# Two attentions of a ViT tower: maxima, centring, keys, values, weighing and normalisation in another issue order

## The diff under test

Nothing is computed differently; only the order of issue changes, in three places:

- VectorE, last attention: `image_centre(0)` is issued ahead of the last block of keys, `image_values(0)` behind `image_max(1)` and `image_centre(1)`, and `image_max(4)` and `image_max(6)` ahead of `image_normalise(0)` and `image_normalise(1)`.
- TensorE, first attention: `pair_weigh(2)` is issued ahead of the first group's output projection.
- TensorE, last attention: `image_scores(1)` is issued ahead of `image_values(0)`, and `image_scores(2)` ahead of `image_values(1)`.

```diff
@@ VectorE, last attention
             dve.wait_ge(loaded["ffn_v_bias"], 16 * 2)
             image_max(0)
+            image_centre(0)
             take_keys(1, TOKENS, "ffn_k_b", range(KC + 1, GROUPS * KC))
-            image_centre(0)
-            image_values(0)
             image_max(1)
             image_centre(1)
+            image_values(0)
             image_max(2)
             image_centre(2)
             image_values(1)
             image_max(3)
             image_sums(0)
             image_centre(3)
+            image_max(4)
             image_normalise(0)
-            image_max(4)
             image_centre(4)
             image_values(2)
             image_max(5)
             image_sums(1)
             image_centre(5)
+            image_max(6)
             image_normalise(1)
-            image_max(6)
             image_centre(6)
             image_values(3)
             image_max(7)
@@ TensorE, first attention
             pair_scores(3)
             pair_weigh(1)
             pair_transposes(2)
+            pair_weigh(2)
             pe.wait_ge(o_done, GI)
             pe.wait_ge(v_taken, 8)
             project_pairs(0, 0)
             project_pairs(0, 1)
-            pair_weigh(2)
             pair_transposes(3)
             pair_weigh(3)
@@ TensorE, last attention
             image_scores(0)
             queries_keys(1, "ffn", TOKENS, nrm, [KC + 1])
+            image_scores(1)
             image_values(0)
-            image_scores(1)
             image_transposes(0)
+            image_scores(2)
             image_values(1)
-            image_scores(2)
             image_weigh(0)
             image_transposes(1)
             image_scores(3)
```

## The computation

```python
def sparse_attn(y):                      # first attention: one window of 64 tokens for each image
    qkv = (y @ qkv_w + qkv_b).reshape(B, nW, WIN, 3, NH, dh)
    q, k, v = (qkv[:, :, :, 0], qkv[:, :, :, 1], qkv[:, :, :, 2])
    scores = jnp.einsum('bwqhd,bwkhd->bwhqk', q, k) * dh ** (-0.5)
    a = jax.nn.softmax(scores, axis=-1)
    o = jnp.einsum('bwhqk,bwkhd->bwqhd', a, v).reshape(B, N, D)
    return o @ proj_w + proj_b
...
xn = _layernorm(x, norm1_w, norm1_b)     # last attention: 65 tokens for each image
qkv = (xn @ qkv_w.T + qkv_b).reshape(Bx, Nx, 3, H, hd).transpose(2, 0, 3, 1, 4)
q, k, v = (qkv[0], qkv[1], qkv[2])
attn = jax.nn.softmax(jnp.einsum('bhqd,bhkd->bhqk', q, k) * scale, axis=-1)
o = jnp.einsum('bhqk,bhkd->bqhd', attn, v).reshape(Bx, Nx, C)
x = x + (o @ proj_w.T + proj_b)
```

## Baseline

| what | value |
|---|---|
| time, median of 3 runs | 302.24 us (301.95 to 302.3) |
| the profiled execution's own time, and its span | 302.07 us, 300.3 us |
| busy in the span: TensorE matmul, VectorE, ScalarE, GpSimd | 91%, 46%, 41%, 20% |
| TensorE busy in 150 to 157, 157 to 164 and 164 to 171 us | 6.27, 6.27 and 6.54 us of 7 |
| VectorE busy in the same stretches | 4.83, 5.53 and 5.41 us |
| granted TensorE clock, 44 to 67 and 143 to 195 us | 1.00 |
| granted TensorE clock, 195 to 210 and 210 to 224 us | 0.51 and 0.55 |

### Its profile

How to read it: one execution, slowest core, us unless ns; L and a number is a source line. 1 busy time by engine, 2 the same in 40 slices (tenths; PEclk the granted TensorE clock), 3 DMA queues, 4 the chain that set the end, 5 groups by cost and what they waited for, 6 DMA issues and landing times.

```text
span 300.3 us, 5897 instructions
## 1 busy us (share of the span) xinstructions
PE 272.2 (91%) x2310; PEld 229.7 (76%) x2310; DVE 138.8 (46%) x331; ACT 124.3 (41%) x319; POOL 60.1 (20%) x63
## 2 busy tenths in 40 slices
PE   4998999889989999988999996899799999999980
PEld 3767986769978788775676773689699999999970
DVE  1148737747734205574578744557102112535520
ACT  1137313546327668843336643430123423423420
POOL 2012300000000021200030000000733755742342
PEclk9999999999999999999999999955569999999996
DMA  6996000000039970000000000020421222311100
GB/s 211 257 258 139 0 0 3 4 3 0 2 116 429 426 293 0 0 3 1 0 2 2 2 2 0 0 74 0 123 72 21 44 49 42 46 24 17 16 0 0
DMA packets 10714, 20.14 MB, mean 67 GB/s; under 512 B 3094, under 2 KB 8480, under 8 KB 9664
## 3 DMA queue, kind: packets, MB, share of 16 engines
q1 hardware_dynamic: 7616, 16.88, 17.3%
q0 software_dynamic: 3072, 2.91, 5.7%
HBM read 18.04 MB, written 2.50 MB: 68 GB/s over the span
## 4 chain that ended last, share of the span: by engine, by line
PE 77%; DVE 8%; ACT 5%; issue 4%; DMA 2%; DVEq 2%; POOL 1%; SPq 0%; POOLq 0%; ACTq 0%
PE ps L1339 26%; PE ps L1929 10%; PE ps L1912 8%; PE ps L1412 6%; PE ps L1916 5%; PE ps L1563 4%; PE ps L1525 2%; PE ps L1702 2%; PE ps L1676 2%; DVEq L1317 2%; PE ps L1691 2%; PE ps L1893 2%; PE ps L1815 1%; PE ps L1456 1%; DMA patches<-in_patches 1%
## 5 line engine op out<-in xcount | busy, mean ns | idle before, releaser
L544 POOL DMA_INDIRECT out_tokens<-xg,row_out x16 | 25.2, 1576 | 38.0 <-DVE xg L1307 29.9
L532 POOL DMA_INDIRECT xg<-x_rows,row_in x16 | 17.6, 1098 | 62.0 <-DVE which L1285 57.4
L1301 DVE COPY xT<-ps 128x232 f32<-128x232 f32 x16 | 6.3, 399 | 41.0 <-PE ps L1893 35.0
L827 ACT ACTIVATE hT<-ps,slots 128x116 f32<-128x116 f32 x48 | 12.8, 365 | 27.3 <-PE ps L1916 27.3
L827 ACT ACTIVATE hT<-ps,spare 128x116 f32<-128x116 f32 x48 | 12.8, 364 | 23.1 <-PE ps L1916 23.1
L495 POOL COPY q_img<-fk 128x195 f32 (+1 forms) x8 | 3.1, 394 | 75.9 <-DVE fk L1050 58.3
L1929 PE MATMUL ps<-slots,hT 128*116 128x192 f32 x96 | 16.9, 326 | 0.0
L1929 PE MATMUL ps<-spare,hT 128*116 128x192 f32 x96 | 16.9, 327 | 0.0
L1563 PE MATMUL ps<-patches,patch_w 128*96 128x256 f32 x48 | 12.6, 423 | 4.1 <-DMA patches<-in_patches 4.1
L1929 PEld LDWEIGHTS ps<-spare,hT 128*116 128x116 f32 x96 | 15.3, 180 | 0.1
L1912 PE MATMUL ps<-xT,slots 128*128 128x116 f32 x96 | 13.7, 299 | 1.8 <-DVE xT L1301 1.8
(11 more groups left out here) (231 smaller groups left out, 645.0 us busy)
## 6 DMA issues: line engine op xcount, KB each, us to landing
slots<-in_experts SPq DMA_DIRECT2D x8, 1156.0 KB, 13.5
patches<-in_patches SPq DMA_DIRECT2D x6, 256.0 KB, 4.8
ff_w<-in_ff_w SPq DMA_DIRECT2D x2, 576.0 KB, 10.6
patch_w<-in_patch_w SPq DMA_DIRECT2D x3, 192.0 KB, 3.9
x_rows<-xrow SPq DMA_DIRECT2D x2, 208.0 KB
out_tokens<-brow SPq DMA_DIRECT2D x1, 390.0 KB
ffn_wo<-in_ffn_wo SPq DMA_DIRECT2D x1, 288.0 KB, 9.5
perf_wq<-in_perf_wq SPq DMA_DIRECT2D x1, 288.0 KB, 7.8
```

The costliest lines, as they stand in the source:

```text
L532: nc.gpsimd.indirect_dma_start(xg[j][:], None, x_rows, bass.IndirectOffsetOnAxis(ap=row_in[:, j:j + 1], axis=0), bounds_check=ALL - 1, oob ...
L544: nc.gpsimd.indirect_dma_start(out, bass.IndirectOffsetOnAxis(ap=row_out[:, j:j + 1], axis=0), xg[j][:, 0:D], None, bounds_check=ALL - 1, ...
L827: nc.scalar.activation(hT[j % 2][:, m], ps[:, 2 * (j % 2) + m % 2, m // 2 * SLOTS:(m // 2 + 1) * SLOTS], ACT.Gelu, bias=expert_weights(j)[ ...
L1301: nc.vector.tensor_copy(xT[j % 3][:].rearrange("p k n -> p (k n)"), ps[:, 6 + j % 2, 0:WT * SLOTS]).then_inc(xt_taken, 1)
```

## On the chip

New time over old: 1.0293, so slower.

The changed kernel takes 311.55 us (median, 310.4 to 312.02) beside 302.27 us before (the forecast started from 302.24 us, the median of the first three of these executions): the ratio is 1.0293, 95% interval 1.0253 to 1.0334. It is slower, as forecast, but by 9.3 us where 2.4 us were forecast. The profiled execution after took 310.4 us, its span is 308.6 us.

A forecast was written before the change was run, and what follows sets the result against it. It took the last attention's chain through ScalarE, VectorE and TensorE, run for every second image, to set the pace: 302.24 + 2.7 (late normalisations) - 0.5 (earlier start) + 0.2 (first attention) = 304.6 us, between 303.4 and 305.6.

The forecast's parts named there:

- the sum: Whole kernel: 302.24 + 2.7 (late normalisations) - 0.5 (start of last attention) + 0.2 (first attention) = 304.6 us.
- the delay that each swap makes by itself: Last attention: maxima of image 4, likewise 6, hold the normalisation back about 1.35 us each, 2.7 us in all.
- the gain at the start: Start of last attention: TensorE's 0.94 us wait before the values mostly filled, about 0.5 us kept at image 2's transposes.
- the weighing ahead of the projection: First attention: TensorE starts 0.2 to 0.3 us later, then does the same work; plus 0.3 us at most.
- The way to a faster kernel: Last attention: chain forward by full 0.94 us, late normalisations hidden, about 301.4 us; chance 0.03 for faster by over 0.2%.

## Review

### Why the forecast of 304.6 us had the right sign and less than a third of the size

The change lets VectorE take the row maxima of images 4 and 6 ahead of the normalisations of images 0 to 3 in the last attention, brings a subtraction and two sets of scores forward at its start, and puts one weighing of the first attention ahead of a projection. It was forecast to cost 2.4 us; it cost 9.3 us (311.55 against 302.27 us).

**The main cause is TensorE's clock, brought down by the two swaps.** The swaps are the maxima of images 4 and 6 put ahead of the normalisations; made alone on the kernel before, they give 312.32 us, the whole of the loss. Each lets the normalisation wait for maxima whose scores end only then, so TensorE's weighing waits 1.64 us where it waited 0.38 us. With those waits the granted clock falls from 2.4 to 1.2 GHz for 7 and for 10 us in the middle of the attention, where it stood at the full level before. The same order with TensorE kept busy by matmuls that compute nothing in the two waits kept the clock at 1.00 past the last weighing, took 305.91 us, and needed 31.13 us from the attention's first scores to the weighing of image 6; without those matmuls the changed kernel needs 38.51 us, the kernel before 29.35 us. Of the 9.16 us lost in this stage, then, 1.78 us are the order of the work and 7.38 us the clock. Behind the stage, 1.37 us come back; the low stretch of the clock in the routing stage is shorter there (about 24 us against 27.3 us).

**The step that failed: the sum took every duration from rows at the full clock.** It had the longer wait of TensorE in hand and priced it only by its length, 2 x 1.35 = 2.7 us for the two swaps; what the fall of the clock behind them costs was put at nothing, without a reason. The two swaps alone cost 9.79 us from the attention's first scores to the weighing of image 6. The clock stood in the table of the profile before (1.00 in the attention, 0.51 and 0.55 from 195 to 224 us), which tells that this kernel can lose it, and the kernel's own filler matmul behind the transposes of images 0 to 5 tells the same. With that filler removed from the kernel before, and no order changed, the time is 310.79 us and the clock is down for 27 us of the attention. The range, whose upper end was 305.6 us, left no room for the clock.

**Right: the delay that each swap makes by itself.** 1.35 us for each was forecast from the start of the scores of image 4 (161.93 us) and the length of the maxima. The maxima of image 4 ahead of the first normalisation, as the only change, delayed the weighing of image 2 by 1.26 us. With that wait filled by matmuls, the weighing of image 6 came 1.27 us later than before.

**Right in kind, too small in size: the gain at the start.** 0.5 us was forecast, for the first subtraction coming ahead of the last keys and the scores of image 1 ahead of the values. The changed kernel with the two swaps undone reaches the weighing of image 6 0.75 us earlier than the kernel before. 2 x 1.27 - 0.75 = 1.79 us agrees with the 1.78 us measured with the two waits filled. This gain is not seen in the whole: that kernel takes 303.18 us, ratio 1.0012 (0.9975 to 1.005). In its profiled execution 0.93 us are lost at the start of the program, in code that is the same in both, and 0.81 us behind the weighing of image 6, where the later low stretch of the clock is about 31 us long against 27.3 us.

**Wrong, but small: the first attention.** Up to 0.3 us was forecast for the weighing ahead of the projection, and the sum took 0.2 us. TensorE does start 0.27 us later there, but this is made up: from the attention's first scores to the next block both kernels take 20.33 us.

**The way to a faster kernel, that TensorE's queued work would hide the late normalisations, did not come about.** Nothing of the 1.64 us is hidden: the values (160.29 us) and the scores of image 4 (161.69 us) had already run, and the weighing was next in TensorE's order. Nor did the whole 0.94 us come forward, but 0.75 us; with all of it the time would have been 302.24 - 0.94 = 301.3 us, not the 301.4 us given.

**Not settled: how long the clock stays down.** With only the maxima of image 4 ahead of the first normalisation, the time is 312.82 us, as much as with both (312.32 us). One long wait and then 20.5 us of low clock, with TensorE busy nearly all of it, cost as much as two waits with 17 us of low clock. What sets the length is not shown by these runs. Read by half microseconds, these traces show a granted clock of 0.50 or 1.00 wherever TensorE works, but for the moments of change, and transposes of the same shape take 0.92 us at the upper level and 1.58 us at the lower. The Trainium skill, "TensorE: Matmul & The Clock Gate", section "What's actually happening", names these two levels, half and full rate. The trace agrees.

### What to carry to other kernels

Where the profile shows the full clock in a stage of short matmuls between waits, treat an added wait of TensorE as worth more than its length: here 1.27 us of delay in one place became 10 us. Before an instruction is put ahead of another on an in-order engine, compare when the inputs of both are there; the one that is ready and that TensorE waits for goes first. If such a wait can't be avoided, matmuls into an unused bank that fill it are worth trying: two matmul calls in the one long wait brought 312.82 us down to 304.79 us.

### What the runs showed of the hardware that was not expected

- In this kernel the clock was also lost without a long gap: with the kernel's own filler matmuls gone, and no wait over 0.94 us in the stage ahead of the fall, the clock was at half for 27 us. The Trainium skill, "TensorE: Matmul & The Clock Gate", section "A second HAM failure mode: psum-queue depth-cycling", tells of short idle times between groups of matmuls by which the clock goes back and forth. The run here agrees that short idle times are enough, at a loss of 8.6 us; but the clock fell once in this stage and stayed down, it did not go back and forth.
- With only the maxima of image 4 ahead of the first normalisation, a TensorE busy for 20.46 of 20.60 us, with small transposes and weighings and a few larger products, did not get its full clock back within this stretch, while in the changed kernel it came back after 7 us of such work.
- The same program can lose the clock for different lengths: executions of the kernel with the swaps undone took 300.67 to 304.98 us, and those at 300.7 us had a mean clock of 0.949, the others of 0.940. The kernel before does the same: of nineteen executions, six with a mean clock of 0.940 took 303.36 to 304.30 us, the others, with 0.944 to 0.946, 301.72 to 302.81 us. A gain of 0.75 us does not show in the time against that.
